# A wait for each half of the hidden layer's low parts, and another order of the first tile's preparation

**Trace summary.** One profiled execution on the slowest core, in us unless ns is written; L12 is line 12 of the kernel. 1 busy time (PEld: TensorE's weight loads), 2 busy tenths in 40 slices (PEclk: granted clock), 3 DMA queues, 4 the chain that ended last, 5 costly groups with the idle time before them and its releaser, 6 DMA issues.

```text
span 714.4 us, 9913 instructions
## 1 busy us (share of the span) xinstructions
PE 706.7 (99%) x3173; PEld 586.8 (82%) x3173; DVE 531.1 (74%) x893; ACT 241.7 (34%) x405; POOL 25.9 (4%) x42
## 2 busy tenths in 40 slices
PE   8999999999999999999999999999999999999997
PEld 7888888888888888888888888888888888888886
DVE  6898676776768768687786777767687686867757
ACT  4543323323233332333333234232332423333231
POOL 5000000000000000000000000000000000000000
PEclk9999999999999999999999999999999999999999
DMA  8825416254251633416254162532515335161402
GB/s 266 184 83 118 118 36 135 66 125 110 62 114 59 139 96 90 103 43 149 84 115 120 24 141 70 121 114 50 126 59 132 103 78 103 54 146 30 109 10 61
DMA packets 117392, 70.49 MB, mean 99 GB/s; under 512 B 11521, under 2 KB 108545, under 8 KB 117377
## 3 DMA queue, kind: packets, MB, share of 16 engines
q1 hardware_dynamic: 114960, 68.66, 40.0%
q10 hardware_dynamic: 2256, 1.64, 0.7%
q0 software_dynamic: 160, 0.01, 0.0%
HBM read 37.77 MB, written 16.78 MB: 76 GB/s over the span
## 4 chain that ended last, share of the span: by engine, by line
PE 97%; DVE 1%; DMA 1%; ACT 0%; POOL 0%; issue 0%; SPq 0%
PE pj L795 97%; DMA x_tok<-in_L_attn_x_dram 1%; PE tp L795 0%; PE pj L907 0%; DVE stats L511 0%; DVE xn_q L517 0%; DVE hidT_lo L542 0%; DVE hid L619 0%; DVE xT_lo L525 0%; ACT hidT_hi L387 0%; ACT xT_hi L382 0%; ACT relu L427 0%; POOL mean_rstd L348 0%; ACT gate L451 0%; DVE yT L669 0%
## 5 line engine op out<-in xcount | busy, mean ns | idle before, releaser
L590 DVE SCALAR_TENSOR_TENSOR zh<-pj,bias,z 128x512 f32<-128x512 f32 x64 | 48.0, 750 | 103.8 <-PE pj L795 93.9
L408 ACT ACTIVATE z<-pj,bias 128x512 f32<-128x512 f32 x64 | 44.0, 688 | 232.8 <-PE pj L795 231.5
L795 PE MATMUL pj<-xT_hi,wz_hi 128*128 128x512 f32 (+1 forms) x260 | 100.4, 386 | 0.0
L795 PE MATMUL pj<-xT_lo,wz_hi 128*128 128x512 f32 (+1 forms) x260 | 100.3, 386 | 0.0
L795 PE MATMUL pj<-xT_hi,wz_lo 128*128 128x512 f32 (+1 forms) x260 | 100.3, 386 | 0.0
L795 PE MATMUL pj<-xT_hi,wh_hi 128*128 128x512 f32 x256 | 99.6, 389 | 0.0
L795 PE MATMUL pj<-xT_hi,wh_lo 128*128 128x512 f32 x256 | 99.6, 389 | 0.0
L795 PE MATMUL pj<-xT_lo,wh_hi 128*128 128x512 f32 x256 | 99.6, 389 | 0.0
L795 PE MATMUL pj<-h_hi,wg_lo 128*128 128x512 f32 (+1 forms) x256 | 98.7, 386 | 0.0
L795 PE MATMUL pj<-h_lo,wg_hi 128*128 128x512 f32 (+1 forms) x256 | 98.7, 386 | 0.0
L795 PE MATMUL pj<-h_hi,wg_hi 128*128 128x512 f32 (+1 forms) x256 | 98.7, 386 | 0.0
(11 more groups left out here) (94 smaller groups left out, 1126.9 us busy)
## 6 DMA issues: line engine op xcount, KB each, us to landing
x_q<-in_L_attn_x_dram SPq DMA_DIRECT2D x64, 256.0 KB, 5.2
x_tok<-in_L_attn_x_dram SPq DMA_DIRECT2D x15, 1024.0 KB, 5.3
xn_q<-x_tok SPq DMA_DIRECT2D x240, 64.0 KB, 2.1
out_dram<-y SPq DMA_DIRECT2D x60, 256.0 KB, 4.3
gate<-in_L_attn_W_g_dram SPq DMA_DIRECT2D x4, 256.0 KB, 8.3
x_tok<-in_L_attn_x_dram SPq DMA_DIRECT2D x2, 256.0 KB, 4.4
hid<-in_L_ffn_Ws_dram SPq DMA_DIRECT2D x4, 128.0 KB, 6.0
w_in<-in_L_ffn_Ws_dram SPq DMA_DIRECT2D x1, 512.0 KB, 11.1
```

What stands on the lines that cost most here:

```text
L408: act.activation(z[:, c % 2, :], u[:, :], ACT.Sigmoid, bias=bias[:, c:c + 1]).then_inc(z_a_ready, 1)
L590: dve.scalar_tensor_tensor(zh[:, c % 2, :], pj_bank(Z_H + 2 * c + 1)[:, :], bias[:, K + c:K + c + 1], z[:, c % 2, :], ALU.add, ALU.mult).t ...
L795: mm = pe.matmul(dst, st, mv, start=(i == 0 and j == 0), stop=end)
```

**Old kernel.**

| what | value |
|---|---|
| time, median of 3 runs | 716.12 us (716.05 to 716.39) |
| time of the profiled execution | 716.17 us |
| its span in the trace | 714.4 us |
| TensorE matmul (PE) busy | 706.7 us (99%) |
| TensorE weight load (PEld) busy | 586.8 us (82%) |
| VectorE (DVE) busy | 531.1 us (74%) |
| ScalarE (ACT) busy | 241.7 us (34%) |
| GpSimd (POOL) busy | 25.9 us (4%) |
| share of TensorE in the chain that ended last | 97% |

**Computes.**

```python
xn = layernorm(x)                                  # 8192 x 512
z = sigmoid(xn @ W_z + b_z)                        # fast and slow halves, 512 together
h = scan(1 - z, z * (xn @ W_h + b_h))              # h[t] = (1-z) * h[t-1] + z * h~
gate = sigmoid(h @ W_g + b_g)
out_shared = square(relu(xn @ Ws1)) @ Ws2          # 512 -> 256 -> 512
prob = trunc(prob)                                 # of the routed experts
out = x + gate * h + (out_shared + out_routed)
```

**Change tried.** The wait for the low parts of the hidden layer, before for both halves ahead of the first output product, becomes one wait for each half inside that product, in all tiles. In the preparation of the first tile VectorE makes the statistics of the last 128 tokens ahead of the low parts of the first, and the last normalisation ahead of the low parts of the second. The filler transposes behind the four groups change from 8, 13, 4 and 0 to 2, 10, 0 and 4.

```diff
--- before.py
+++ after.py
@@ -720,11 +720,11 @@
             x0_apply(0)
             x0_stats(2)
             x0_apply(1)
+            x0_stats(3)
             x0T_lo_part(0)
-            x0_stats(3)
             x0_apply(2)
+            x0_apply(3)
             x0T_lo_part(1)
-            x0_apply(3)
             split_lo("z", 0)
             x0T_lo_part(2)
             x0T_lo_part(3)
@@ -855,13 +855,13 @@
                         pe.wait_ge(w_ready["w2"], m + 1)
                     three(pj_bank((OUT_LAST if last else OUT)[m])[:, :],
                           [(columns(w2_hi, f, m), columns(w2_lo, f, m), hidT_hi[:, f, :], hidT_lo[:, f, :]) for f in range(KF)],
+                          (lambda f: pe.wait_ge(hid_lo_ready, KF * t + f + 1)) if m == 0 else None,
                           ).then_inc(products_done, 1)
 
                 pe.wait_ge(z_a_ready, 2 * (K * t + 2) + 2)
                 gate_product(0)
                 if last:
                     pe.wait_ge(zh_ready, K * t + 3)
-                    pe.wait_ge(hid_lo_ready, KF * t + KF)
                     out_product(0)
                     pe.wait_ge(z_a_ready, 2 * (K * t + 3) + 2)
                     out_product(2)
@@ -901,7 +900,7 @@
 
             pe.wait_ge(ident_ready, 1)
             keep_busy(22)
-            for s, filler in enumerate((8, 13, 4, 0)):
+            for s, filler in enumerate((2, 10, 0, 4)):
                 pe.wait_ge(xn_ready, s + 1)
                 for k in range(K):
                     mm = pe.transpose(pj[s + 1][:, k * P:(k + 1) * P], xn_0[:, s, k * P:(k + 1) * P], ident[:, :])
```

**Predicted.** The prediction took TensorE to set the time, busy 706.7 of 714.4 us. It summed 0.34 us from the last tile's wait and 0.2 us from the start to 0.54 us, expecting 715.6 us, range 715.2 to 716.1.

**After the run.** About level: a run takes 0.17% less time than it did.

The changed kernel took 715.5 us (median of 22 runs, 715.34 to 716.42), the kernel before 716.3 us (median of 22 runs beside them, 716.05 to 718.66). The ratio is 0.9983 with a 95% interval of 0.9976 to 0.9989, which is 1.2 us of 716.3, more than the 0.8 us between the medians and more than twice the forecast of 0.54 us. The number can only be understood from the spread: 9 of the 22 runs of the kernel before took over 717.2 us (717.23 to 718.66), and none of the changed kernel. The mean of the kernel before is 717.01 us, 716.19 us without those nine; the mean of the changed kernel is 715.63 us. Of the 1.38 us between the means, the nine long executions are 0.82 us and all others 0.56 us.

The account below looks back on a forecast made before the run.

Parts of the forecast that it names:

- The finer wait gives nothing in the middle tiles: Middle tiles: one matmul starts every 0.227 us without a gap, so a finer wait on the low parts gives nothing.
- The wait in the last tile is worth its gap of 0.34 us: Last tile, first output product: matmul due at 694.75 starts at 695.09; a wait per half wins all 0.34 us.
- The products start about 0.2 us earlier, near 11.55: First tile: earlier last statistics bring transposes about 0.7 us forward; products start near 11.55 instead of 11.78, about 0.2 us won.
- Time can come from two places only: Whole kernel: gains only at the start of the product stream and at the one wait in the last tile.
- the shorter filler can only cost time, if the clock falls: Before the products: 38 filler matmuls instead of 47 might halve the clock, losing 1.5 to 2 us (717.5 us); slower chance 0.05.
- The granted clock is 1.00 up to the products: Stretch before the products: profile shows granted clock 1.00; a fall was thought unlikely, new gaps being about 0.4 us each.

**Why the prediction was too small.**

The main cause of the measured outcome is the shortened fillers, to which the forecast gave no gain. The mean time fell by 1.38 us, and 0.82 us of it are executions near 718 us (9 of 22 were over 717.2 us before, from here on called long) that no longer occur. The other two parts were forecast: the lowest time fell by 0.71 us (716.05 to 715.34), 0.45 us by the wait for each half and about 0.25 us by the earlier start. With the wait for each half alone the lowest time fell from 716.04 to 715.59 us, with the preparation of the first tile alone to 715.75 us.

- **The finer wait gives nothing in the middle tiles: right.** With it alone the time fell by 0.45 to 0.48 us, which the last tile accounts for by itself.
- **The wait in the last tile is worth its gap of 0.34 us: mechanism right, term too small.** From the last gate matmul to the next product it was 2.03 us before and 1.58 us after: 0.45 us. The gap was 0.34 us, and the matmuls behind it lost another 0.1 us, since the first one after the stop was 0.30 us ahead of the next instead of 0.23 us, and the next distances were 0.23 to 0.24 us.
- **The products start about 0.2 us earlier, near 11.55: mechanism right, a little too small.** They started at 11.44 instead of 11.78. The transposes of the first group came 0.09 us earlier in that execution (6.36 instead of 6.45 us), so about 0.25 us belong to the change. The order of VectorE alone gave 0.25 us in the lowest time, with the fillers as they had been. Not every execution keeps the gain: in the profiles of the order alone and of the whole preparation alone the second product's weights came late from memory, and 0.29 and 0.26 us were lost there again.
- **"Time can come from two places only", and the shorter filler can only cost time, if the clock falls: the step that failed.** The fillers were counted as protection of the clock and not as work in TensorE's queue. With the fillers alone changed, 0 of 12 runs were long, and the mean fell by 0.28 us, although the lowest time rose by 0.2 us. With the order alone changed 4 of 12 were long, and the mean rose by 0.24 us, although the lowest time fell by 0.25 us. Over all runs with the 22 fillers at the beginning, 27 of 100 were long with the old fillers behind the groups (kernel before 20 of 76, wait alone 3 of 12, order alone 4 of 12) and 1 of 46 with the new ones (0 of 22 of the changed kernel, 1 of 12 with the preparation alone, 0 of 12 with the fillers alone). A profile at 718.41 us, of the kernel before with 14 instead of 22 fillers at the beginning, shows one way in which they cost time: TensorE ran at its lower level up to 12.4 us, the 13 fillers behind the second group took 2.84 us instead of 1.58 us, the transposes of the third group waited behind them, and the products started 1.96 us late. In the changed kernel with 14 fillers at the beginning the granted clock was 0.51 from 7.9 to 11.3 us, and the products started only 0.62 us late; the lower level was also shorter there, 3.4 instead of 6.03 us.
- **The granted clock is 1.00 up to the products: read from one execution, and from a column that need not show it.** For that execution the reading was right, with the 13 fillers in 1.58 us. But the column also says 1.00 in the stretch of the 718.41 us profile in which 29 matmuls started 0.21 us apart, the lower level, ahead of the first rise; in the other profile, after a rise, it says 0.51. The distance of the matmuls tells the level in both cases. The forecast also subtracted its 0.54 us from 716.12 us, the median of three runs between 716.05 and 716.39 us, and took these for the whole spread.

What stays open: no trace of the kernel before itself was taken in an execution near 718 us, so how the old fillers make these is argued from the kernels with 14 fillers at the beginning. The mean granted clock speaks for the lower level, 0.9975 in 11 long runs of the kernel before against 0.9991 in 43 others. It does not say in which stretch the clock was low, and the profiled execution at 718.41 us has a mean of 0.999, so the long runs of the kernel before may have met the lower level another way, after a first rise. The one long run with the preparation alone, 717.80 us, had a granted clock of 1.000 and is not explained.

**What to carry to other kernels.**

Filler work that keeps an engine's clock up stands in that engine's queue: cost it at the lower level, where 13 fillers lasted 2.84 us here instead of 1.58 us, and let it end before the next real work is ready at that price. A wait that stops a matmul stream cost its gap of 0.34 us and 0.1 us of slower restart behind it, so measure such a wait from the last matmul ahead to the start of the next whole product. An earlier start is worth only what the next supplier allows: here late weights took back up to 0.29 us. Where a stage runs once at the start, look at the spread of many runs before pricing it from one trace.

**What the runs showed of the hardware.**

TensorE's level in the preparation differs between executions, with the same instructions up to there. In the profile of the kernel before, the 22 fillers at the beginning took 4.08 us, in that of the changed kernel 4.66 us and with the fillers alone changed 4.81 us: the rise came at another time. With 14 of them the first rise came at 12.4 us in one profile; in the other the higher level was there at 6.3 us, and the clock fell at 7.9 us, after TensorE had stood idle for 1.61 and 0.37 us. The Trainium skill, "TensorE: Matmul & The Clock Gate", section "What's actually happening", says that the lower clock is the default and that activity releases it. The trace of the changed kernel agrees: its 22 fillers at the beginning took 4.66 us and started 0.21 us apart, the 10 behind the second group, after the rise, took 1.25 us and started 0.11 us apart.
